# A second softmax scaled inside a transposed score pass: the logarithm of its coefficient as extra rows of the stack

### What is the reference?

```python
x = x + 0.5 * ffn(layernorm(x))
# attention, q, k1, k2, v: [4, 16, 512, 8]
s1 = einsum('bhqd,bhkd->bhqk', q, k1) * SCALE      # causal mask on both
s2 = einsum('bhqd,bhkd->bhqk', q, k2) * SCALE
attn = softmax(s1) - sigmoid(lambda_logit)[None, :, None, None] * softmax(s2)
denom = maximum(sum(abs(attn), axis=-1, keepdims=True), 1e-06)
x = x + (einsum('bhqk,bhkd->bhqd', attn / denom, v)) @ Wo.T
x = x + 0.5 * ffn(layernorm(x))
```

### Which lines change?

The product on GpSimd and the broadcast of c are gone. ScalarE takes the logarithm of c, GpSimd splits it into three bf16 parts, and these travel, as the maxima do, through a turn on TensorE and HBM into three further rows of the stack. A third score pass (`scaled_pe`), transposed and masked like the second and for the second softmax alone, then gives s2 - m2 + log c; ScalarE exponentiates it (`scaled_act`) into a buffer of its own of four slots, from which VectorE takes the maximum. The exponentials of the two softmaxes have three and two slots instead of three pairs; the stack has five slots instead of three; the splitting of the maxima goes from VectorE to GpSimd, and the diagonal block's exponential becomes two instructions. The setup writes the constant rows (zeros or ones) of five slots and three groups. The coefficient's sigmoid is kept at or above 1e-30. In the diff below, left-out lines of the two splitting functions repeat the same pattern of copy and subtract.

```diff
-AUX = 6
+
+PARTS = 3
...
-E_SLOTS = 3
-STACKS = 3
-
-UNITS = [(0, 0, 2), (0, 2, 4), (1, 0, 2), (1, 2, 4), (2, 0, 4), (3, 0, 4)]
+E1_SLOTS, E2_SLOTS, T_SLOTS = 3, 2, 4
+STACKS = 5
+
+UNITS = [(0, [0]), (0, [1]), (1, [0]), (1, [1]), (2, [0, 1]), (3, [0, 1])]
 
...
-COPY_SUMS, BACK, COEF, TURN_COEF = SUMS_DONE + 1, SUMS_DONE + 2, SUMS_DONE + 3, SUMS_DONE + 4
-T_AT = [34, 35, 37, 38, 40, 41]
-U_AT = [36, 37, 39, 40, 42, 43]
+COPY_SUMS, BACK, COEF, LOG, TURN_LOG = [SUMS_DONE + k for k in (1, 2, 3, 4, 6)]
+T_AT = [36, 37, 39, 40, 42, 43]
+U_AT = [t + 1 for t in T_AT]
 USUM_AT = [41, 42, 44, 45]
+LOAD_AHEAD = 10
...
-                            r = slice(64 * par, 64 * par + ROWS + AUX)
+                            r = slice(64 * par, 64 * par + ROWS + 2 * PARTS)
                             ins = pe.matmul(ot[par][:, m * Wt:(m + 1) * Wt], stack[r, slt, 1 + st, h, j * P:(j + 1) * P],
                                             stack[r, slt, 0, h, j * P:SEQ], start=False, stop=True, skip_group_check=True)
                             if m == len(items_t) - 1:
                                 ins.then_inc(job_p, 1)
+
+            def scaled_pe(pe, n, k):
+
+                j, hs = UNITS[k]
+                W = J_WIDTH[j]
+                o = [None, None]
+                for par in range(2):
+                    o[par] = empty(pe, "t", n, k, par)
+                    mask_pe(pe, o[par][:, 0:len(hs) * W].rearrange("p (m c) -> p m c", c=W)[:, :, 0:P], maskTb, len(hs))
+                if k == 0:
+                    pe.wait_ge(l_in[n % 2], 2 * 16 * (n // 2 + 1))
+                for m, h in enumerate(hs):
+                    for par in range(2):
+                        r = slice(64 * par, 64 * par + ROWS + 3 * PARTS)
+                        ins = pe.matmul(o[par][:, m * W:(m + 1) * W], stack[r, n % STACKS, 2, h, j * P:(j + 1) * P],
+                                        stack[r, n % STACKS, 0, h, j * P:SEQ], start=False, stop=True, skip_group_check=True)
+                        if m == len(hs) - 1:
+                            ins.then_inc(job_p, 1)
+
+            def exps(st, n):
+                return E2[:, n % E2_SLOTS] if st else E1[:, n % E1_SLOTS]
...
-                                        EX[:, n % E_SLOTS, st, J_AT[j] + a * W:J_AT[j] + (a + 1) * W],
+                                        exps(st, n)[:, J_AT[j] + a * W:J_AT[j] + (a + 1) * W],
...
+                if scaled_at(g):
+                    scaled_pe(pe, *scaled_at(g))
                 n = quad_at(g, TURN_MAX)
                 if n is not None:
-                    pe.wait_ge(mp_d, n + 1)
+                    pe.wait_ge(mp_p, n + 1)
                     pe.matmul(empty(pe, "max", n)[0:96, 0:P], MP[:, n % 2, :], identb[:], start=True, stop=True).then_inc(job_p, 1)
...
                     ins.then_inc(job_p, 1)
-                n = quad_at(g, TURN_COEF)
+                n = quad_at(g, TURN_LOG)
                 if n is not None:
-                    pe.wait_ge(c_d, n + 1)
-                    pe.transpose(empty(pe, "coef", n)[0:4 * BPB, 0:P], C[:, n % 3].rearrange("p a i -> p (a i)"), ident[:]).then_inc(job_p, 1)
+                    pe.wait_ge(lp_p, n + 1)
+                    pe.matmul(empty(pe, "log", n)[0:48, 0:P], LP[:, n % 2, :], identb[:], start=True, stop=True).then_inc(job_p, 1)
...
             def exp_act(a_, n, s):
                 w, items = SLOT[s]
                 j, W = BPB - w, w * P
-                if s == 0 and n >= E_SLOTS:
-                    a_.wait_ge(usum_p, n - E_SLOTS + 1)
+                if s == 0 and n >= E1_SLOTS:
+                    a_.wait_ge(usum_p, n - E1_SLOTS + 1)
+                if s == 2 and n >= E2_SLOTS:
+                    a_.wait_ge(sums_p, n - E2_SLOTS + 1)
                 st, h = items[0]
                 for par in range(2):
                     o = filled(a_, "exp", n, s, par)
                     lo = J_AT[j] + (2 * par + h) * W
                     if w == 1:
-                        ins = a_.activation(EX[:, n % E_SLOTS, :, lo:lo + 2 * W], o[:].rearrange("p (t c) -> p t c", t=2), ACT.Exp)
+                        a_.activation(exps(0, n)[:, lo:lo + 2 * W], o[:, 0:2 * W], ACT.Exp)
+                        ins = a_.activation(exps(1, n)[:, lo:lo + 2 * W], o[:, 2 * W:4 * W], ACT.Exp)
                     else:
-                        ins = a_.activation(EX[:, n % E_SLOTS, st, lo:lo + len(items) * W], o[:, 0:len(items) * W], ACT.Exp)
+                        ins = a_.activation(exps(st, n)[:, lo:lo + len(items) * W], o[:, 0:len(items) * W], ACT.Exp)
                     ins.then_inc(job_a, 1)
+
+            def scaled_act(a, n, k):
+                j, hs = UNITS[k]
+                cols = len(hs) * J_WIDTH[j]
+                u = n * len(UNITS) + k
+                if u >= T_SLOTS:
+                    a.wait_ge(u_d, u - T_SLOTS + 1)
+                for par in range(2):
+                    o = filled(a, "t", n, k, par)
+                    a.activation(E2C[:, u % T_SLOTS, par * cols:(par + 1) * cols], o[:, 0:cols], ACT.Exp).then_inc(job_a, 1)
...
+                if scaled_at(g):
+                    scaled_act(a, *scaled_at(g))
...
-                n = quad_at(g, TURN_COEF)
+                n = quad_at(g, LOG)
                 if n is not None:
-                    o = filled(a, "coef", n)
+                    a.wait_ge(c_d, n + 1)
                     if n >= 2:
-                        a.wait_ge(cd_out, 16 * (n - 1))
-                    a.copy(cT[:, n % 2, :], o[0:4 * BPB, 0:P]).then_inc(job_a, 1)
+                        a.wait_ge(lp_p, n - 1)
+                    a.activation(LC[:, n % 2, :], C[:, n % 3].rearrange("p a i -> p (a i)"), ACT.Ln).then_inc(log_a, 1)
+                n = quad_at(g, TURN_LOG)
+                if n is not None:
+                    o = filled(a, "log", n)
+                    if n >= 2:
+                        a.wait_ge(ld_out, 16 * (n - 1))
+                    a.copy(lT[:, n % 2, :], o[0:48, 0:P]).then_inc(job_a, 1)
...
-            def unit(n, st, k):
-                j, lo, hi = UNITS[k]
-                W = J_WIDTH[j]
-                return EX[:, n % E_SLOTS, st, J_AT[j] + lo * W:J_AT[j] + hi * W].rearrange("p (a c) -> p a c", c=W)
-
             def greater_dve(v, n, k):
-                v.wait_ge(t_p, n * len(UNITS) + k + 1)
-                v.tensor_tensor(unit(n, 0, k), unit(n, 0, k), unit(n, 1, k), ALU.max).then_inc(u_d, 1)
+                j, hs = UNITS[k]
+                W, u = J_WIDTH[j], n * len(UNITS) + k
+                taken(v, "t", n, k, 1)
+                e1 = exps(0, n)[:, J_AT[j]:J_AT[j] + 4 * W].rearrange("p (b c) -> p b c", b=2)[:, :, hs[0] * W:(hs[-1] + 1) * W]
+                e2c = E2C[:, u % T_SLOTS, 0:2 * len(hs) * W].rearrange("p (b c) -> p b c", b=2)
+                v.tensor_tensor(e1, e1, e2c, ALU.max).then_inc(u_d, 1)
...
-            def scaled_pool(pool, n, k):
-                j, lo, hi = UNITS[k]
-                if k == 0:
-                    pool.wait_ge(c_in, 16 * (n + 1))
-                pool.tensor_tensor(unit(n, 1, k), unit(n, 1, k), cb[:, lo:hi, j * P:SEQ], ALU.mult).then_inc(t_p, 1)
+            def split_pool(pool, n):
+
+                mp = MP[:, n % 2].rearrange("p (x k y) -> p x k y", x=4, k=PARTS)
+                nm = NM[:, n % 2].rearrange("p (x y) -> p x y", x=4)
+                rm = RM[:].rearrange("p (x y) -> p x y", x=4)
+                pool.wait_ge(maxed, SLOTS * (n + 1))
+                if n >= 1:
+                    pool.wait_ge(mp_p, n)
+                if n >= 2:
+                    done(pool, "max", n - 2)
+                pool.tensor_copy(mp[:, :, 0, :], nm).then_inc(split_p, 1)
+                pool.wait_ge(split_p, 3 * n + 1)
+                pool.tensor_tensor(rm, nm, mp[:, :, 0, :], ALU.subtract).then_inc(split_p, 1)
...
+            def log_pool(pool, n):
+
+                lp = LP[:, n % 2].rearrange("p (x k y) -> p x k y", x=2, k=PARTS)
+                lc = LC[:, n % 2].rearrange("p (x y) -> p x y", x=2)
+                rl = RL[:].rearrange("p (x y) -> p x y", x=2)
+                pool.wait_ge(log_a, n + 1)
+                if n >= 1:
+                    pool.wait_ge(lp_p, n)
+                if n >= 2:
+                    done(pool, "log", n - 2)
+                pool.tensor_copy(lp[:, :, 0, :], lc).then_inc(lsplit_p, 1)
...
+                pool.tensor_tensor(lp[:, :, 2, :], rl, lp[:, :, 1, :], ALU.subtract).then_inc(lp_p, 1)
...
-                for k in range(len(UNITS)):
-                    n = quad_at(g, T_AT[k])
-                    if n is not None:
-                        scaled_pool(pool, n, k)
+                n = quad_at(g, SLOTS)
+                if n is not None:
+                    split_pool(pool, n)
+                n = quad_at(g, LOG + 1)
+                if n is not None:
+                    log_pool(pool, n)
...
-                    done(sp, "exp", n - STACKS, SLOTS - 1, 1)
+                    done(sp, "t", n - STACKS, len(UNITS) - 1, 1)
...
```

(113 more changed lines are left out.)

27 lines of the change are left out of this document (5 added, 22 removed).

### What does the profiler show before the change?

One profiled execution on the slowest core, in us unless ns is written; L12 is line 12 of the kernel. 1 busy time (PEld: TensorE's weight loads), 2 busy tenths in 40 slices (PEclk: granted clock), 3 DMA queues, 4 the chain that ended last, 5 costly groups with the idle time before them and its releaser, 6 DMA issues.

```text
span 772.6 us, 13172 instructions
## 1 busy us (share of the span) xinstructions
PE 524.1 (68%) x4410; PEld 270.6 (35%) x4410; DVE 497.8 (64%) x880; ACT 293.9 (38%) x675; POOL 386.8 (50%) x328
## 2 busy tenths in 40 slices
PE   3439953279985878886969689769689661326882
PEld 2328842023332323332423234223234220115782
DVE  3622221364798779998989898998887783541222
ACT  1014423035643464543555345444356320003451
POOL 5723433021076186686474855672765686531441
PEclk9999995567988799989889799899899775556996
DMA  8645542312212043212133121021111006014554
GB/s 228 102 112 167 165 124 89 128 48 82 90 33 89 1 171 99 87 35 88 57 107 106 47 89 60 30 88 62 43 59 59 39 17 204 0 23 129 165 171 137
DMA packets 51800, 70.09 MB, mean 91 GB/s; under 512 B 8152, under 2 KB 35192, under 8 KB 49688
## 3 DMA queue, kind: packets, MB, share of 16 engines
q1 hardware_dynamic: 48984, 63.61, 26.6%
q0 software_dynamic: 2496, 5.13, 2.0%
q10 hardware_dynamic: 256, 0.53, 0.5%
HBM read 51.51 MB, written 18.65 MB: 91 GB/s over the span
## 4 chain that ended last, share of the span: by engine, by line
PE 34%; DVE 26%; POOL 13%; DMA 10%; issue 8%; SPq 4%; ACT 4%; POOLq 0%; ACTq 0%; DVEq 0%
DVE arena L1143 10%; DVE NM L1099 7%; POOL arena L1253 6%; PE sums L892 5%; PE score L587 5%; PE score L867 3%; POOL rows_by_expert L489 3%; DMA cb<-coefficients 3%; PE sums L598 3%; PE sums L905 2%; PE score L839 2%; PE turn L598 2%; PE turn L877 2%; PE turn L839 2%; DVE xn_a L379 2%
## 5 line engine op out<-in xcount | busy, mean ns | idle before, releaser
L1253 POOL TENSOR_TENSOR arena<-arena,cb 128x1024 f32<-128x1024 f32 (+1 forms) x96 | 212.2, 2239 | 80.1 <-DMA cb<-coefficients 80.0
L1099 DVE TENSOR_REDUCE NM<-score 128x2 f32<-128x1024 f32 (+3 forms) x176 | 195.9, 1119 | 78.2 <-PE score L867 77.5
L999 ACT ACTIVATE arena<-turn 128x512 f32<-128x512 f32 (+1 forms) x320 | 160.3, 554 | 125.7 <-PE turn L877 125.5
L1143 DVE TENSOR_TENSOR arena<-arena 128x1024 f32<-128x1024 f32 (+1 forms) x96 | 164.3, 1716 | 25.0 <-POOL arena L1253 24.9
L892 PE MATMUL sums<-arena,VE 128*32 128x128 f32 (+3 forms) x1024 | 106.6, 505 | 2.0 <-ACT oT L1034 1.9
L839 PE MATMUL score<-maskb,identb 128*128 128x128 bf16 (+2 forms) x352 | 64.2, 268 | 41.1 <-DVE NM L1099 41.1
L650 POOL DMA_INDIRECT rows_by_token<-arena,home x46 | 44.0, 957 | 87.5 <-DVE arena L637 87.5
L867 PE MATMUL score<-stack 48*128 48x128 bf16 (+3 forms) x512 | 71.8, 330 | 20.0 <-DMA stack<-stacks 20.0
L839 PE MATMUL turn<-maskTb,identb 128*128 128x128 bf16 (+2 forms) x352 | 69.8, 261 | 15.9 <-ACT arena L999 14.9
L877 PE MATMUL turn<-stack 54*128 54x128 bf16 (+3 forms) x512 | 70.8, 324 | 7.3 <-DMA stack<-maxima 7.3
L905 PE MATMUL sums<-arena,ones 128*32 128x128 f32 (+3 forms) x512 | 54.0, 501 | 30.2 <-DVE arena L1143 30.2
(11 more groups left out here) (169 smaller groups left out, 641.4 us busy)
## 6 DMA issues: line engine op xcount, KB each, us to landing
cb<-coefficients SPq DMA_DIRECT2D x16, 1024.0 KB, 4.7
arena<-in_L_ffn_w_dram SPq DMA_DIRECT2D x46, 256.0 KB, 2.9
stack<-stacks SPq DMA_DIRECT2D x96, 96.0 KB
stacks<-parts SPq DMA_DIRECT2D x12, 384.0 KB, 2.5
stacks<-parts SPq DMA_DIRECT2D x12, 256.0 KB, 2.7
arena<-rows_by_expert SPq DMA_DIRECT2D x46, 64.5 KB, 1.9
arena<-rows_by_token SPq DMA_DIRECT2D x8, 256.0 KB, 3.5
stacks<-parts SPq DMA_DIRECT2D x12, 128.0 KB, 2.5
```

What stands on the lines that cost most here:

```text
L999: ins = a_.activation(EX[:, n % E_SLOTS, st, lo:lo + len(items) * W], o[:, 0:len(items) * W], ACT.Exp)
L1099: v.tensor_reduce(NM[:, n % 2].rearrange("p (b g i) -> p b g i", b=2, i=BPB)[:, :, at:at + m, w - 1], score[:, g % 2, :, 0:m * W].rearrang ...
L1143: v.tensor_tensor(unit(n, 0, k), unit(n, 0, k), unit(n, 1, k), ALU.max).then_inc(u_d, 1)
L1253: pool.tensor_tensor(unit(n, 1, k), unit(n, 1, k), cb[:, lo:hi, j * P:SEQ], ALU.mult).then_inc(t_p, 1)
```

### How fast was the old version?

| | us |
|---|---|
| time, median of 3 (lowest to highest) | 774.37 (772.55 to 780.53) |
| profiled execution: its time / its span | 774.68 / 772.6 |
| mean granted TensorE clock | 0.833 of full speed |
| PE busy (matmul) | 524.1, 68% |
| DVE busy | 497.8, 64% |
| POOL busy | 386.8, 50% |
| ACT busy | 293.9, 38% |
| chain that ended last | PE 34%, DVE 26%, POOL 13%, DMA 10%, issue 8% |

### What was predicted before the run?

VectorE and TensorE together were taken to bound the middle part, TensorE after the change; 26 us saved there and 8 us in the drained end gave 774 - 34 = 740 us, range 704 to 774 us.

### Faster or slower?

New time over old: 1.0179, so slower.

The kernel after takes 789.43 us (median of 4, 785.14 to 791.78), against 773.65 us for the kernel before on the same chip: 1.0179 of it, with a 95% interval of 1.0105 to 1.0253. The profiled execution, the fastest of the four, took 785.14 us with a span of 783.4 us, at a mean granted clock of 0.904 (before: 774.68, 772.6 and 0.833).

The account below looks back on a forecast made before the run.

Parts of the forecast that it names:

- Relief of VectorE: Four-head score passes: without GpSimd's product, maxima need about 90 instead of 164.3 us, some 74 less; splitting takes away 20 more.
- 26 us in all: Net saving forecast for the roughly 430 us middle part with the score passes, each 50 us becoming 47.
- 73 us of TensorE work: Third pass's 256 score and 192 mask matmuls, about 73 us added to TensorE on the path, 8.5 in each 50.
- with 4.5 us of waits left, 50 us become 47: Middle part: TensorE, the new bound, needs about 42.5 of 50 us at a clock near 0.93, plus 4.5 of waits.
- has room: ScalarE in the score passes: 192 more exponentials at about 0.55 us, 106 us, which it was said to have room for.
- The drained end: End of the attention stage, where GpSimd's products hold up everything: removing them gives perhaps 8 us more.
- The stated way to the slower side: Clock stays 0.86, 8 of 12.8 us waits stay (three turn banks, logarithms' trip): 50 become 53.7, 806 us; slower-by-over-1% chance 0.15.

### Why was the prediction wrong?

It said 740 us, faster; the kernel takes 789 us and is slower. The forecast was 774 us less 26 us for the steady attention (first to last row maximum) and 8 us for its drained end (from there to the last turned sums). The traces give the 49 us between forecast and result so: 28.2 us lost before the attention, forecast as nothing; 19.5 us that the steady part did not give; 2.2 us more than forecast from the drained end; and some 4 us because the profiled execution was that much below its median.

**Main cause of the outcome, missing from the sum.** The change has five stack slots and three groups of constant rows instead of three and two, so its setup issues 60 small DMAs instead of 24, all on SyncE's queue and all ahead of the first mixture's copies and loads. Each holds the queue for 0.703 us, with 0.745 us from one to the next. The attention began 28.2 us later (first row maximum at 175.9 instead of 147.7 us). With 36 of these writes issued during the attention instead, and nothing else changed, the kernel took 758.2 us and was faster than the old one; with 36 such writes added to the old kernel, that one took 799.9 us instead of 772.0. Moving this loop is enough to turn the sign of the result. The prediction went through the removed product, the added pass, ScalarE and the drained end, and had no term for the setup, although the loop stood in the change.

The Trainium skill, page "DMA: Bandwidth & Descriptors", section "Issuing engines are not separate DMA queues", says that starting DMAs from several engines saves only the time on the sequencer, which is usually small beside the DMA. For the 256 KB weight loads the trace before agrees: 0.333 us of the queue, 2.9 us until they land. For the 6 KB writes no landing is in the trace, but each holds the queue 0.703 us, 42 us for the 60, so here that time was not small.

**Relief of VectorE: right in kind.** The prediction took 74 us from the elementwise maxima and 20 us from the splitting of the row maxima. The maxima fell by 60 us (164.3 to 104.2); the splitting had taken 16.3 us; and VectorE as a whole fell by 98.6 us, since the normalised rows, which the prediction left out, fell too, from 26.4 to 9.2 us. Leaving out GpSimd's product and the broadcast, and nothing else, gave the same relief: the maxima took 1.06 us on average instead of 1.72. The trace before puts it on the product and not on the broadcast: maxima over 1024 columns took 1.21 us where they overlapped no product and 2.34 us on average where they overlapped one, and by the kernel's own waits a broadcast never runs beside a product. The Trainium skill, page "SBUF — State Buffer", section "SBUF: two separate sides", says that a VectorE operation with two SBUF inputs and a GpSimd operation that reads SBUF need the same pair of ports, that whichever starts first holds it for its whole instruction, and that the other is blocked. The trace agrees, and goes further: the longest maximum, 6.1 us, was held up by three products one after another.

**Removal and addition were netted and never priced apart.** "26 us in all" for the steady part was the difference of two terms, each taken too small. Without product and broadcast and with nothing in their place, the kernel took 642.2 us, 130 us less than before. Of that, 94.6 us were in the steady stretch: 57.0 us of TensorE's idle time and 37.6 us of its busy time, which shrank as the clock rose from 0.86 to 0.97. All that the change puts in the place of the product, with the constant rows written late, brought the kernel back to 758.2 us, so it costs 116 us, where the prediction had put 73 us of TensorE work.

**The step that failed in the steady part** was "with 4.5 us of waits left, 50 us become 47". It added busy times of one engine and set the waits without a source. Over the 440.8 us that the stretch took before (the prediction had reckoned with some 430), it means 374.7 us of TensorE's busy time and 39.7 us of waits. Measured were 379.0 and 55.3 us: the rows came out about as forecast, and the waits made 15.6 of the 19.9 us that were missing. Of those 55.3 us, 45.2 were waits for ScalarE to empty one of the three banks. The pass adds twelve tiles per quad to the 22 that go through these banks from TensorE to ScalarE and back, and on that way a tile costs its mask, its matmuls and its exponential one after another (0.23, 0.37 and 0.61 us in one instance after). Three runs bear on it. Adding only the pass's TensorE work to the kernel without product gave 692.0 us (+50). Putting the tiles through with almost no TensorE work gave 749.7 us (+107, of which some 19 us may be its lower clock, and 26.5 us are in the drained end and not in the steady part); both together gave 758.2 (+116). Cutting only the length of the pass's exponentials, with ScalarE over a third idle before and after, gave 27 us. So the length of the exponentials lies on the path. The share of the banks as such isn't shown apart: the runs with the tiles also have the logarithm's path, the split of the last exponential into two and fewer slots for the second softmax, and no run had a fourth turn bank.

**ScalarE "has room"** was true of its busy time (49% of the span after) and said nothing of its place on the path.

**The drained end:** forecast 8 us, measured 10.2, which is luck in the netting. The removal alone shortened this end by 39.2 us (81.1 to 41.9), and what replaced it put 29.0 us back.

**The stated way to the slower side** named the three banks and a clock that stays at 0.86, for 806 us. The waits for the banks were real, the clock rose instead to 0.95, and what turned the sign was neither.

### What carries over to other kernels?

Read the setup part of a change as work on a queue: count the DMA issues, multiply by the issue time that the trace has for them, and ask what waits behind them; if nothing needs them yet, issue them later. When work moves from an engine beside the path to a pair that hands tiles to each other, don't price it by busy time against idle time, but by how much longer the round of fill, empty and refill becomes. And when a change takes one thing away and puts another in its place, run the removal alone first: here it showed 130 us to be had, of which the replacement kept 14 even with its setup writes moved out of the way.

### What did the runs show of the hardware?

- A DMA issue of 3 rows of 2 KB from SyncE takes 703 ns of its queue (median of 60, lowest 703), and the next starts 0.745 us after it, so that 36 make 27 us. A 256 KB weight load holds the same queue only 333 ns, so the bytes don't set this time.
- An elementwise maximum of VectorE on two SBUF inputs can lose several GpSimd products in a row: one of 0.95 us took 6.08 us. Row maxima read from `score`, which lies in PSUM, were not slowed by the same products (1.12 us on average with them and without).
- With the third pass's matmuls left out at the same order of tiles, the granted clock was lower and part of the time was not gained: in the stretch it was 0.94 with the third pass, 0.92 without its masks and 0.89 without nearly all of its TensorE work. It is not the number of matmuls as such: without product and third pass it was 0.97.
- TensorE's busy time can rise by 24 us at the same work and the same time: with the same number of matmuls, each 0.355 us on average, they only overlapped less. Busy time and named waits do not tell by themselves what a change of order will bring.
